# Routed MLP with layer norm: the last power ahead of gamma on GpSimd, SyncE's waits moved to the end, the unit matrix rounded behind the first GELU

### What is the reference?

```python
out_nr  = gelu(x @ w1_nr  + b1_nr)  @ w2_nr  + b2_nr      # 256 -> 256 -> 256
out_tsr = gelu(x @ w1_tsr + b1_tsr) @ w2_tsr + b2_tsr     # 256 -> 256 -> 256
h       = gelu(x @ w1_sr + b1_sr)                         # 256 -> 512
out_sr  = gelu(h @ w2_sr + b2_sr) @ w3_sr + b3_sr         # 512 -> 256 -> 256
c = condition[:, None, None]
out = where(c == 0, out_nr, where(c == 1, out_tsr, where(c == 2, out_sr, 0)))
y = x + out
mu, var = mean(y, axis=-1), mean((y - mu) ** 2, axis=-1)
return (y - mu) * rsqrt(var + 1e-5) * gamma + beta
```

### What was edited?

Three places. In `pool_finish` GpSimd computes the power of the last group ahead of the gamma product of the next-to-last group instead of behind it. SP no longer waits, at step s, for the scatter of group s-2 to land; it runs through its steps to its four plain stores and waits for all scatters behind them. On ScalarE the copy that rounds the unit matrix to fp32r comes behind the one-element GELU instead of ahead of it.

```diff
-            def sp_step(s):
-
-                if s >= 2:
-                    sp.wait_ge(stored[s - 2], 16)
-
             def sp_finish(g):
                 store_half(sp, seq_regs, taken_regs, g - 1, 0)
+
+                for s in range(g + 1):
+                    if s != g - 1:
+                        sp.wait_ge(stored[s], 16)
                 sp.wait_ge(stored_next, 16 * PER)
-                sp.wait_ge(stored[g], 16)
-
-            each_step(sp, cls, sp_step, sp_finish)
+
+            each_step(sp, cls, lambda s: None, sp_finish)
...
             def pool_finish(g):
+                root(g)
                 times_gamma(g - 1, 2)
-                root(g)
                 plus_beta(g - 1, 2)
                 scatter(g, True)
...
             act.wait_ge(consts, CONSTS)
+            nc.scalar.activation(warm[:, :], ident[0:1, 0:1], ACT.Gelu)
             nc.scalar.activation(ident_r[:, :], ident[:, :], ACT.Copy).then_inc(ident_done, 1)
-            nc.scalar.activation(warm[:, :], ident[0:1, 0:1], ACT.Gelu)
```

### Where does the old version spend its time?

One profiled execution on the slowest core, in us unless ns is written; L12 is line 12 of the kernel. 1 busy time (PEld: TensorE's weight loads), 2 busy tenths in 40 slices (PEclk: granted clock), 3 DMA queues, 4 the chain that ended last, 5 costly groups with the idle time before them and its releaser, 6 DMA issues.

```text
span 109.0 us, 1787 instructions
## 1 busy us (share of the span) xinstructions
PE 88.5 (81%) x523; PEld 77.6 (71%) x523; DVE 76.0 (70%) x194; ACT 65.7 (60%) x106; POOL 66.4 (61%) x79
## 2 busy tenths in 40 slices
PE   0269989999999999999999999999999999800000
PEld 0157768868889888898998989989889899700000
DVE  5579085662656672739989999899898979897400
ACT  0994239995986046895967949779597672150000
POOL 6337900029776330006769997879878798989600
PEclk9999999999999999999999999999999999996555
DMA  0895788000498990000004030040220401005282
GB/s 5 277 300 186 228 257 281 15 0 3 132 323 253 398 409 33 0 6 0 0 6 192 9 140 32 9 192 0 110 89 6 192 3 42 21 0 197 47 242 80
DMA packets 5572, 12.85 MB, mean 118 GB/s; under 512 B 800, under 2 KB 2864, under 8 KB 5552
## 3 DMA queue, kind: packets, MB, share of 16 engines
q0 software_dynamic: 2736, 9.44, 23.5%
q1 hardware_dynamic: 2668, 2.89, 8.2%
q10 hardware_dynamic: 148, 0.27, 1.6%
HBM read 8.40 MB, written 4.72 MB: 120 GB/s over the span
## 4 chain that ended last, share of the span: by engine, by line
PE 62%; POOL 14%; ACT 6%; DVE 4%; DMA 4%; issue 3%; ACTq 1%; POOLq 0%; DVEq 0%
PE ps_a L761 7%; PE ps_a L763 7%; PE ps_a L762 7%; PE ps_x L746 6%; PE ps_f L823 6%; PE ps_f L821 6%; PE ps_f L822 6%; POOL xs L393 4%; PE ps_f L862 4%; DMA bias_rows<-L_cond_b_sr_dram 4%; PE ps_f L804 3%; POOL xs L388 3%; POOL out_dram L401 3%; POOL rstd L378 3%; ACT h_hi L457 2%
## 5 line engine op out<-in xcount | busy, mean ns | idle before, releaser
L388 POOL TENSOR_TENSOR xs<-xs,gamma_b 128x768 f32<-128x768 f32 (+1 forms) x8 | 14.3, 1791 | 8.0 <-ACT xs L461 7.8
L823 PE MATMUL ps_f<-wf_hi,f_hi 128*128 x64 | 18.0, 282 | 0.0
L822 PE MATMUL ps_f<-wf_lo,f_hi 128*128 x64 | 18.0, 282 | 0.0
L821 PE MATMUL ps_f<-wf_hi,f_lo 128*128 x64 | 18.0, 282 | 0.0
L457 ACT ACTIVATE f_hi<-ps_a,bias_cols 128x512 fp32r<-128x512 f32 x16 | 11.0, 689 | 9.9 <-PE ps_a L856 4.7
L761 PE MATMUL ps_a<-x_hi,w_lo 128*128 128x512 f32 x40 | 16.6, 415 | 0.3 <-DVE x_lo L685 0.3
L763 PE MATMUL ps_a<-x_hi,w_hi 128*128 128x512 f32 x40 | 15.7, 392 | 0.0
L762 PE MATMUL ps_a<-x_lo,w_hi 128*128 128x512 f32 x40 | 15.6, 391 | 0.0
L349 POOL DMA_INDIRECT xs<-x_dram,load_idx x11 | 11.3, 1029 | 6.4 <-DVE load_idx L578 3.5
L461 ACT ACTIVATE xs<-xs,shift,rstd 128x256 f32<-128x256 f32 x23 | 12.1, 595 | 4.2 <-POOL shift L382 4.2
L458 ACT ACTIVATE ps_a<-ps_a,bias_cols 128x512 f32<-128x512 f32 x22 | 14.4, 654 | 0.0
(11 more groups left out here) (138 smaller groups left out, 190.0 us busy)
## 6 DMA issues: line engine op xcount, KB each, us to landing
w_raw<-L_cond_w_sr_dram SPq DMA_DIRECT2D x2, 512.0 KB, 4.4
wf_raw<-L_cond_w_sr_dram SPq DMA_DIRECT2D x1, 256.0 KB, 5.1
w_raw<-L_cond_w_tsr_dram SPq DMA_DIRECT2D x1, 256.0 KB, 6.7
w_raw<-L_cond_w_nr_dram SPq DMA_DIRECT2D x1, 256.0 KB, 6.9
wf_raw<-L_cond_w_tsr_dram SPq DMA_DIRECT2D x1, 256.0 KB, 7.1
wf_raw<-L_cond_w_nr_dram SPq DMA_DIRECT2D x1, 256.0 KB, 7.2
out_dram<-xs ACTq DMA_DIRECT2D x4, 64.0 KB, 2.4
out_dram<-xs SPq DMA_DIRECT2D x4, 64.0 KB, 3.1
```

The lines of the kernel that those rows point to most:

```text
L388: nc.gpsimd.tensor_tensor(tiles, tiles, spread(gamma_b, n), ALU.mult).then_inc(gam_pool, 1)
L821: nc.tensor.matmul(dst, fl[:, kt, toks], w_hi, start=False, stop=False)
L822: nc.tensor.matmul(dst, fh[:, kt, toks], w_lo, start=False, stop=False)
L823: mm = nc.tensor.matmul(dst, fh[:, kt, toks], w_hi, start=False, stop=last)
```

### How fast was the old version?

| | before |
|---|---|
| time, median of 3 runs | 110.48 us (110.17 to 110.58) |
| time of the profiled execution | 110.82 us |
| span of the profiled execution | 109.0 us |
| granted TensorE clock, mean | 0.953 |
| busy PE / DVE / ACT / POOL | 88.5 / 76.0 / 65.7 / 66.4 us |
| chain that ended last, by engine | PE 62%, POOL 14%, ACT 6%, DVE 4%, DMA 4%, issue 3% |

### What was expected?

The prediction took GpSimd's serial work and then the output stores to bound the kernel's end; 0.7 us counted of a possible 0.9, with 0 to 0.1 expected at the start, gave 110.48 - 0.7 = 109.8 us, range 109.2 to 110.4.

### What happened to the run time?

The kernel now needs 0.72% less time.

| | before | after |
|---|---|---|
| median, measured together | 110.92 us (110.17 to 111.72) | 110.08 us (109.65 to 110.79) |
| ratio | | 0.9928, 95% interval 0.9909 to 0.9948 |
| span of the profiled execution | 109.0 us | 108.4 us |

A forecast was written before the change was run, and what follows sets the result against it.

The forecast's parts named there:

- VectorE waited for the power: At the end, VectorE finished its own two tiles at 99.58 us and sat idle 0.71 us for GpSimd's power.
- GpSimd's sum stays the same: At the end, GpSimd's gamma (1.27 us), power (0.99) and beta (1.24) keep their total when the power goes first.
- beta pays a little for standing right behind gamma: On GpSimd at the end, beta waits some 0.1 us for gamma and ends at 101.6 us.
- the scatter issues 0.35 to 0.6 us sooner: The last scatter issues between 101.65 and 101.9 us instead of 102.27.
- SP's stores issue some 1.35 us sooner: At the end, without the scatter wait, SP's stores issue beside ScalarE's at about 101.9 us instead of 103.27.
- SP's last store was the last transfer before: At the kernel's end, bytes moving after 107.0 us were taken to fit SP's last store as the very last transfer.
- the possible gain: At the end, the kernel ends near 106.3 us instead of 107.2, possible 0.9 us, of which 0.7 was counted.
- moving SP's stores away leaves the scatter to end the kernel near 106.3 us: With SP's stores issued beside ScalarE's, the last scatter ends the kernel, near 106.3 us instead of 107.2.
- the stores' overlap costs a part of the gain: Both queues' stores and the last scatter overlap and share DMA engines, so 0.7 us of the possible 0.9 counts.
- the strongest way to the other side: At the end, DMA engines limit, the scatter's landing stretches by what its issue gained, and time stays at 110.4 us.
- the table load saved at the start: ScalarE loses one 1.28 us table load but later idled 3.34 us for TensorE, so 0 to 0.1 us gained.
- The sum of 0.7 us: Whole kernel: 110.48 us less 0.7 us gives the forecast of 109.8 us.

### Why was the prediction right in size and wrong about what lands last?

The main cause of the measured gain is the last scatter's earlier issue. GpSimd's power for the last group, put ahead of the gamma product, let VectorE finish the last group 0.93 us sooner (101.02 instead of 101.95 us) and the scatter go out 0.57 us sooner; it did not gain the whole 0.93 us because GpSimd's own beta, done at 101.50, is now what the scatter follows. That reorder alone gave ratio 0.9915 (0.9882 to 0.9948), the whole change 0.9928 (0.9909 to 0.9948). With the reorder kept and the scatter alone held back by 0.58 us through an unused product of GpSimd, the ratio was 0.9997 (0.9966 to 1.0029), measured against the kernel before like the reorder alone: the gain hangs on the scatter's issue, to within 0.3%, and not on VectorE's end or on the plain stores' start, which stayed where they were.

Point by point:

- That VectorE waited for the power, that GpSimd's sum stays the same, that beta pays a little for standing right behind gamma, and that the scatter issues 0.35 to 0.6 us sooner: right. Measured 0.57 us, of which 0.12 us is the whole program running earlier in that trace, so 0.45 us against the scatter ahead of it; beta's wait took 0.07 us.
- That SP's stores issue some 1.35 us sooner without the waits for earlier scatters: right, 1.44 us (103.27 to 101.83). The wait was what held them: in all four traces that keep it, SP's first store issued 1.6 to 1.7 us behind the landing of the next-to-last scatter.
- That SP's last store was the last transfer before: right in the trace (it landed at 107.8 us, the scatter at 106.8). But the 107.2 us that the prediction gave it is about where the bytes stop moving, and it was set against a landing of the scatter (106.3 us); landing against landing, the possible gain would have been 1.5 us and not 0.9. The step that failed is what was drawn from it: that moving SP's stores away leaves the scatter to end the kernel near 106.3 us, and that this accounts for a good part of the gain. SP's waits alone gave ratio 0.9968 (0.9941 to 0.9996), with the scatter's landing stretched from 4.6 to 6.1 us, and beside the reorder they added nothing that shows: 0.9913 (0.9883 to 0.9943) with them, 0.9915 without. In the kernel after, the scatter landed at 106.2 us and the last plain store at 107.2. The stores were not three chains of which the longest counts; they share the engines, and a landing time is not carried over when its neighbours move.
- That the stores' overlap costs a part of the gain (0.2 us set aside): the right idea, applied to the wrong side. Nor did the strongest way to the other side come, that the scatter's landing stretches by what its issue gained: it took 4.5 us against 4.6, and stretched only where SP's stores came early and the scatter did not. The collision was already there before, between the late scatter and SP's last stores, and the reorder took it apart. From 8.5 us behind the next-to-last scatter on, 0.22 MB of the last one were still to move with it held back, and 0.02 MB with it early, and SP's last store, issued 8.5 and 8.6 us behind it, landed after 3.0 and 2.0 us. That a scatter some 0.5 us earlier moved the last landing by about 0.9 us is read from the mean over traces: it lay 10.4 to 10.5 us behind the next-to-last scatter in the three traces with the early issue and all stores (mean 10.5), 10.9 to 11.8 us in the four with the late one (mean 11.4). Those are single traces and the four spread over 0.9 us (in the kernel before, the nearest of the four, SP's last store landed after 2.0 us as well), but the two sets don't meet, and their distance fits the times (0.9915 of 111.0 us is 0.94 us less).
- That the table load saved at the start brings 0 to 0.1 us: not contradicted, ratio 0.9995 (0.9970 to 1.0020) alone, which leaves room for 0.3 us of gain. ScalarE had 3.34 us of idle time behind it before and after, and 3.0 us in the trace of that part alone. The Trainium skill, "ScalarE: Activation LUTs", section "Table sets: the hidden batching unit", says that cheap functions such as copy are in every table set; the trace agrees, as the copy behind the GELU ran without a load of its own. The load that went took 1.28 us, in agreement with the ~1283 ns for a load in the section "What ACT_TABLE_LOAD costs" of that page of the Trainium skill.
- The sum of 0.7 us, against 0.84 us between the medians (110.92 and 110.08; the forecast of 109.8 us started from 110.48, the median of three runs): the size came out near because an overrated share of SP's waits made up for an underrated one of the scatter. That is luck in the parts, not a sum that held.

That the three queues share the engines, and that the last landing waits for this, shows in one more run. With SP's four stores (0.26 MB) left out of the kernel after (their sequences stay unwritten), the last plain store landed 0.7 us sooner, and the ratio to the kernel before was 0.9846 (0.9797 to 0.9896). In the kernel after, ScalarE's, SP's and the scatter's packets took 28.5%, 42.2% and 27.1% of the engines' time between 105 and 106 us, and moved 0.11, 0.11 and 0.10 MB. The Trainium skill, "DMA: Bandwidth & Descriptors", section "Queues, rings and completion order", says that each DMA engine goes round the queues that have work, packet by packet; the trace agrees so far as all three moved nearly the same bytes side by side in that stretch; the order of single packets was not read.

What stays open: with SP's waits moved alone (its stores early, the scatter late), the engines moved only 185 GB/s in the 2.5 us in which the kernel after moved 277, though two queues had their stores ready. What holds the plain stores to that rate was not measured. Without SP's stores the span ended 0.9 instead of 1.2 us behind the last landing; the difference lies between the last two branches of SP's own program (0.17 instead of 0.51 us), and why it is there was not measured. Nor was whether SP's waits beside the reorder are worth anything below 0.4%.

### What carries over to other kernels?

When several queues store at the end, the transfer that lands last can be the victim and not the cause: ask which queue's bytes it shares the engines with, and try to issue the largest of these transfers sooner. Here that was the scatter of 0.52 MB; whether its size or only its place made it count was not tested. Test such a reading by holding back one issue alone; the one that takes the gain away is the one that mattered. An operation whose inputs are long ready and for which another engine waits belongs ahead of one that nobody waits for, even if the sum of its own engine stays the same.

### What did the runs show of the hardware?

- The landing time of one and the same indirect scatter of a group (0.52 MB) at the end was 4.3, 4.4, 4.5, 4.6, 4.9, 4.9, 5.2 and 6.1 us over eight traces, and 3.4 us in the median over the kernel's scatters; the longest is that with SP's waits moved alone, where both queues' plain stores start 0.4 us ahead of it. The profile gives the landings of plain stores in the order of issue. A plain store of 64 KB landed after 1.9 to 4.3 us.
- A plain store's issue usually holds its queue for 0.31 to 0.50 us, but a late one of a burst took 0.77 to 1.26 us (SP's third or fourth, ScalarE's fourth), in six of the seven traces that have both engines' stores. The exception is the one with SP's waits moved alone (0.31 to 0.42 us); without SP's stores ScalarE's fourth took 0.62 us.
